# Scores per head on 32 array rows, thirty weight chunks unsplit, and one explicit list of steps per engine

**Profile.** The page is one execution under the profiler, slowest core; times in us unless marked ns, Lnnn a source line. Parts: engine busy times, 40 slices in busy tenths (PEclk is TensorE's granted clock), DMA queues, the critical chain, the costliest instruction groups (busy, mean ns, idle before and its releaser), DMA issues.

```text
span 289.8 us, 4651 instructions; the slowest of 8 cores (280.2 to 289.8 us)
## 1 busy us (share of the span) xinstructions
PE 239.0 (82%) x1408; PEld 201.4 (69%) x1408; DVE 211.4 (73%) x556; ACT 155.1 (54%) x422; POOL 110.2 (38%) x97
## 2 busy tenths in 40 slices
PE   0398198399995978999999999795977929999995
PEld 0297196276874845679998999684855619999894
DVE  4679479995888598578976956889475567888421
ACT  1754357575541399536465656154299356476210
POOL 8554145755269045379300000469055167000000
PEclk9999788768887588888888888868599986999999
DMA  7954983592158000034598885136600004788001
GB/s 179 292 152 120 240 197 94 155 218 64 38 156 209 37 0 2 0 98 134 135 280 233 251 224 175 38 126 186 149 12 2 0 11 135 191 249 216 0 2 72
DMA packets 25512, 36.76 MB, mean 127 GB/s; under 512 B 3088, under 2 KB 9488, under 8 KB 25488
## 3 DMA queue, kind: packets, MB, share of 16 engines
q1 hardware_dynamic: 25488, 36.47, 46.8%
HBM read 32.78 MB, written 0.52 MB: 115 GB/s over the span
## 4 chain that ended last, share of the span: by engine, by line
PE 52%; DVE 23%; DMA 9%; ACT 8%; issue 4%; POOL 2%; SPq 1%; DVEq 0%; ACTq 0%
PE p_bank L503 7%; PE p_bank L504 7%; PE p_bank L505 7%; PE s_bank L491 4%; DMA w_stage<-in_weights 4%; PE s_bank L493 4%; PE s_bank L496 4%; ACT probs L650 3%; PE p_bank L491 3%; PE p_bank L493 3%; PE p_bank L496 3%; DVE w_lo L738 3%; PE t_bank L551 3%; DVE probs L778 2%; DVE z L730 2%
## 5 line engine op out<-in xcount | busy, mean ns | idle before, releaser
L628 ACT ACTIVATE w_hi<-w_stage 128x512 fp32r<-128x512 f32 x112 | 67.2, 626 | 31.9 <-DMA w_stage<-in_weights 30.8
L896 POOL TENSOR_TENSOR w_lo<-w_stage,w_hi 128x512 fp32r<-128x512 f32 x38 | 53.5, 1425 | 21.6 <-ACT w_hi L628 21.6
L738 DVE TENSOR_TENSOR w_lo<-w_stage,w_hi 128x512 fp32r<-128x512 f32 x74 | 51.6, 731 | 2.1 <-ACT w_hi L628 2.1
L650 ACT ACTIVATE probs<-probs,mn 128x128 f32<-128x128 f32 x96 | 37.3, 394 | 10.6 <-DVE mn L778 10.6
L905 POOL TENSOR_TENSOR probs<-probs,rsum 128x512 f32<-128x512 f32 x24 | 25.5, 1070 | 39.3 <-DVE rsum L786 39.2
L918 POOL TENSOR_TENSOR rstd<-var_eps,minus_half 128x1 f32<-128x1 f32 x10 | 5.7, 576 | 68.3 <-DVE var_eps L721 68.3
L639 ACT ACTIVATE qk_tmp<-p_bank,cols 128x256 f32<-128x256 f32 x24 | 11.4, 474 | 35.8 <-PE p_bank L496 35.8
L850 DVE CAST qh_hi<-probs 128x256 fp32r<-128x256 f32 x32 | 11.5, 360 | 21.6 <-ACT probs L684 21.4
L503 PE MATMUL p_bank<-w_hi,qh_hi 128*128 128x512 f32 x64 | 26.7, 417 | 0.4 <-DVE qh_lo L852 0.4
L504 PE MATMUL p_bank<-w_lo,qh_hi 128*128 128x512 f32 x64 | 26.5, 414 | 0.0
L540 PE MATMUL s_bank<-k_diag,qh_hi 128*128 128x512 f32 x24 | 12.8, 535 | 16.3 <-DVE qh_lo L750 9.0
(11 more groups left out here) (78 smaller groups left out, 547.7 us busy)
## 6 DMA issues: line engine op xcount, KB each, us to landing
w_stage<-in_weights SPq DMA_DIRECT2D x112, 256.0 KB, 4.0
k_diag<-k_dense SPq DMA_DIRECT2D x48, 64.0 KB, 3.0
rows<-in_rows SPq DMA_DIRECT2D x8, 256.0 KB, 5.3
x<-in_x SPq DMA_DIRECT2D x2, 256.0 KB, 3.0
probs<-in_enc SPq DMA_DIRECT2D x1, 512.0 KB, 6.2
out<-x SPq DMA_DIRECT2D x2, 256.0 KB, 2.2
mask<-in_mask SPq DMA_DIRECT2D x1, 128.0 KB, 4.8
mask<-in_mask SPq DMA_DIRECT2D x1, 64.0 KB, 3.1
```

The lines of the kernel that those rows point to most:

```text
L628: nc.scalar.activation(w_hi[:, n % SLOTS, :], w_stage[:, n % STAGES, :], ACT.Copy)\
L650: e = nc.scalar.activation(part, part, ACT.Exp, bias=mn[:, t, j:j + 1], scale=-1.0, accum_out=sums[:, t, j:j + 1])
L738: nc.vector.tensor_tensor(w_lo[:, n % SLOTS, :], w_stage[:, n % STAGES, :], w_hi[:, n % SLOTS, :].bitcast(F32), ALU.subtract).then_inc(w_l ...
L896: nc.gpsimd.tensor_tensor(w_lo[:, n % SLOTS, :], w_stage[:, n % STAGES, :], w_hi[:, n % SLOTS, :].bitcast(F32), ALU.subtract)\
```

**Starting point.**

| what | value |
|---|---|
| median of 3 runs (lowest to highest) | 288.69 us (287.61 to 291.29) |
| profiled execution, slowest core (core 1): span | 289.8 us |
| busy: PE, PEld, DVE, ACT, POOL | 239.0, 201.4, 211.4, 155.1, 110.2 us |
| chain that ended last: PE, DVE, DMA, ACT, issue, POOL | 52%, 23%, 9%, 8%, 4%, 2% |
| ACT rounding of weights (L628), x112 | 67.2 us busy, 626 ns each |
| DVE low parts of weights (L738), x74 | 51.6 us busy, 731 ns each |
| POOL low parts of weights (L896), x38 | 53.5 us busy, 1425 ns each |
| PE unsplit fp32 128x128 transposes (L551), x96 | 17.1 us busy |
| mean granted clock of the core | 0.844 |

**Computes.**

```python
def attention(q, k, v, mask):                      # 16 heads of 32
    scores = jnp.einsum('bhqd,bhkd->bhqk', q, k) / jnp.sqrt(jnp.float32(HD))
    scores = scores * mask - 10000.0 * (1.0 - mask)
    probs = jax.nn.softmax(scores, axis=-1)
    return jnp.einsum('bhqk,bhkd->bhqd', probs, v)
# layer 0 (group 0: self attention, group 1: cross attention)
x = x + merge(attention(q, k, v of layernorm(x) @ w_qkv + b_qkv, ltor_mask)) @ w_ao + b_ao
x = x + merge(attention(q of layernorm(x) @ w_q, k, v of enc @ w_kv, cross_mask)) @ w_co + b_co
x = x + gelu(layernorm(x) @ w1 + b1) @ w2 + b2     # 512 -> 2048 -> 512
# layer 1 (group 2: cross attention with a mask of keys, then a second MLP of the same sizes)
```

**Change tried.** The kernel is rewritten around four lists, one for each compute engine, which name its steps in order; a step's number of arrivals on the semaphore of its kind is counted from the lists. What it does:

- Scores: each head is one unsplit fp32 matmul of 128 columns that contracts over the 32 array rows on which the head's queries and keys lie. Two such matmuls, of two tiles on different rows, make a step, and a step waits for the one before it on the same pair of tiles. `k_diag`, `k_dense`, its zeroing and its 48 placing DMAs are gone, and queries and keys are no longer split.
- Thirty of the 112 chunks (`WHOLE`: all 12 of Q, 8 of H, 8 of O, 2 of F) are not split: one fp32 matmul instead of three fp32r ones. The other 82 are split as before.
- Q, and the first four H chunks of each MLP, run as two products, one for each batch entry (`q`, `h`), 128 columns wide, so one batch entry can go ahead of the other.
- The eight PSUM banks are one pool, handed out in the order of the list; 14 slots for raw chunks and 14 for split ones in place of 6 and 16.
- The biases of V are added to the contexts instead of to V; the scale of the scores is in the masks; the weights are laid out in memory in the new order; part of the work on probabilities, layer norms and copies moves between ACT, DVE and POOL.
- One x, and the columns of parameters, are loaded through ACT's DMA queue; the result is stored in four halves instead of two wholes.

```diff
-PACE = {("K", 0): 1, ("K", 1): 2, ("K", 2): 1, ("Q", 0): 1, ("S", 0): 1, ("O", 1): 2, ("Z", 4): 1,
-        "V": 2, "H": 2, "F": 1, "G": 2}
-EARLY = 4
-STAGES = 6
-SLOTS = 16
-LEAD, LATE_LEAD = 11, 13
-LOAD_LAG = 2
-KEY_LAG = 1
-FIRST_OUT = 4
-FIRST_SUM = 5
-TURN_LAG = 4
-EXP_LAG = 1
-SUM_LAG = 2
+PE_ORDER = """
+Z.0.1.0 Z.0.1.1 Z.0.0.0 Z.0.0.1 q.0.1.0 q.0.0.1 q.0.0.2 q.0.1.2 q.0.0.0 K.0.0 K.0.1 q.0.0.3 q.0.1.1 S.0.0.0.0
+q.0.1.3 S.0.0.0.1 K.0.3 K.0.2 S.0.0.0.2 S.0.1.0.0 S.0.0.0.3 S.0.0.1.0 S.0.1.1.0 S.0.1.0.1 S.0.0.1.1 S.0.1.1.1
...
+H.1.4 H.1.15 H.1.10 H.1.12 H.1.14 H.1.13 F.1.1.2 h.1.1.1 h.1.1.0 F.1.0.14 F.1.0.2 F.1.1.3 H.1.9 H.1.8 F.1.0.4
+F.1.0.3 F.1.1.14 F.1.1.4 H.1.7 H.1.5 F.1.1.12 H.1.11 F.1.1.1 F.1.0.12 F.1.0.1 F.1.1.15 F.1.0.10 F.1.0.15 H.1.6
+F.1.0.9 F.1.1.10 F.1.1.9 F.1.1.8 F.1.0.8 F.1.1.11 F.1.1.7 F.1.0.11 F.1.1.6 F.1.0.7 F.1.1.5 F.1.0.5 F.1.0.6 F.1.0.0
...
+DVE_ORDER = """
+ST.0.1 ST.0.0 ZN.0.1 ZN.0.0 cw EZ.0.1.0 EZ.0.0.0 SH.0.1 SL.0.1 sK.0.0 SL.0.0 sK.0.1 EH.1 ms EL.1 Eq.0.0.0 EL.0
...
+WHOLE = """
+F.0.12 F.0.3 H.0.0 H.0.1 H.0.2 H.0.3 H.1.0 H.1.1 H.1.2 H.1.3 O.0.0 O.0.1 O.1.0 O.1.2 O.1.3 O.2.0 O.2.2 O.2.3 Q.0.0
+Q.0.1 Q.0.2 Q.0.3 Q.1.0 Q.1.1 Q.1.2 Q.1.3 Q.2.0 Q.2.1 Q.2.2 Q.2.3
+"""
+RAW_SLOTS = 14
+SPLIT_SLOTS = 14
+H_RAW = 6
+H_SLOTS = 6
 PROBS = 6
-S_BANKS, T_BANKS, P_BANKS = 3, 3, 2
-QK_RING, H_RING, H_TMP, ROWS_RING, PT_RING = 4, 6, 4, 3, 2
-
-
...
+SPLIT_LEAD = 6
+BANK_LAG = {'S': 5, 'T': 1, 'G': 2}
+SP_FIRST = 'x0 enc0 w0 w1 w2 w3 w4 w5 enc1 w6 masks w7 w8 w9'
+SP_LATER = {21: 'row4', 29: 'row0', 31: 'row3', 40: 'row1', 60: 'row2'}
...
+def slots_of(items, left_at, count):
+
+    held = [(-1, None)] * count
+    slot, before = {}, {}
+    for item in items:
+        k = min(range(count), key=lambda j: held[j][0])
+        slot[item], before[item] = k, held[k][1]
+        held[k] = (left_at(item), item)
+    return slot, before
+
+
+RAW_SLOT, RAW_BEFORE = slots_of(
+    CHUNKS, lambda c: LAST_AT[c] if c in WHOLE_CHUNKS else FIRST_AT[c] - SPLIT_LEAD, RAW_SLOTS)
+
+SPLIT_ORDER = [s[1:] for s in ORDERS["act"] if s[0] == "r"]
+W_SLOT, W_BEFORE = slots_of(SPLIT_ORDER, lambda c: LAST_AT[c], SPLIT_SLOTS)
+
...
+BANK, BANK_BEFORE = slots_of(FILLS, lambda f: FILL_END[f] + BANK_LAG.get(kind_of(f), 0), 8)
...
-            def place_keys(g, c):
-
-                sp.wait_ge(qk_lo_done, k_order(g, c))
-                if g:
-                    sp.wait_ge(s_full, TILES * (g - 1) + KC * (NB - 1) + c + 1)
-                else:
-                    sp.wait_ge(zeros_done, 2)
-                for j in range(HJ):
-                    part = slice(j * HD, (j + 1) * HD)
-                    sp.dma_start(k_diag[part, c, :, :, batch(j)].bitcast(F32),
-                                 k_dense[part, g % 2, c, :, :].bitcast(F32).rearrange("p e (b k) -> p e b k", b=NB))\
-                        .then_inc(k_placed[c], 16)
...
+            last_sums = [numbers(s)[1] for s in of_kind("dve", "RG") if numbers(s)[0] == 1]
+            for n, b in enumerate(last_sums):
+                for half in range(2):
+                    sp.wait_ge(halves_done, 2 * n + half + 1)
+                    part = slice(half * D // 2, (half + 1) * D // 2)
+                    sp.dma_start(out[b][:, part], x[:, b, part]).then_inc(stored, 16)
+            sp.wait_ge(stored, 16 * 2 * NB)
...
+            def take_bank(step):
+                for fill in fills_of(step):
+                    if FIRST_OF_FILL[fill] == step and BANK_BEFORE[fill] is not None:
+                        pe.wait_ge(*did(reader_of(BANK_BEFORE[fill])))
+
...
+            def columns(step, dst, kind, g, batches, chunk):
+
+                whole, hi, lo = sources(kind, g)
+                at = slice(batches[0] * S, (batches[-1] + 1) * S)
+                take_bank(step)
+                await_source(kind, g, batches, chunk in WHOLE_CHUNKS)
+                await_weights(chunk)
+                if chunk in WHOLE_CHUNKS:
+                    w = w_raw[:, RAW_SLOT[chunk], :]
+                    for c in range(KC):
+                        last = nc.tensor.matmul(dst, w[:, block(c)], whole[:, c, at], start=(c == 0), stop=(c == KC - 1))
+                else:
+                    n = W_SLOT[chunk]
+                    for c in range(KC):
+                        nc.tensor.matmul(dst, w_hi[:, n, block(c)], hi[:, c, at], start=(c == 0), stop=False)
+                    for c in range(KC):
+                        nc.tensor.matmul(dst, w_lo[:, n, block(c)], hi[:, c, at], start=False, stop=False)
+                    for c in range(KC):
+                        last = nc.tensor.matmul(dst, w_hi[:, n, block(c)], lo[:, c, at], start=False, stop=(c == KC - 1))
+                last.then_inc(signal(step), 1)
+
+            def row_product(step, dst, whole, hi, lo, chunk, first, final):
+
+                if chunk in WHOLE_CHUNKS:
+                    last = nc.tensor.matmul(dst, whole, w_raw[:, RAW_SLOT[chunk], :], start=first, stop=final)
+                else:
+                    n = W_SLOT[chunk]
+                    nc.tensor.matmul(dst, hi, w_hi[:, n, :], start=first, stop=False)
+                    nc.tensor.matmul(dst, hi, w_lo[:, n, :], start=False, stop=False)
+                    last = nc.tensor.matmul(dst, lo, w_hi[:, n, :], start=False, stop=final)
+                last.then_inc(signal(step), 1)
...
+            def batch_queries(step):
+                g, b, c = numbers(step)
+                at = c % 2 * S
+                columns(step, bank(fill_of(step))[:, at:at + S], "Q", g, [b], chunk_of(step))
...
             def scores(step):
-                _, g, i = step
-                b, c = divmod(i, KC)
-
-                pe.wait_ge(qk_lo_done, nth(QK, ("Q", g, c)))
-                pe.wait_ge(k_placed[c], 16 * HJ * (g + 1))
-                await_bank(S_FILLS, S_BANKS, s_taken, step)
-                dst = s_bank(step)
-                nc.tensor.matmul(dst[:], qh_hi[:, c, batch(b)], k_diag[:, c, 0, b, :], start=True, stop=False)
-                nc.tensor.matmul(dst[:], qh_lo[:, c, batch(b)], k_diag[:, c, 0, b, :], start=False, stop=False)
-                nc.tensor.matmul(dst[:], qh_hi[:, c, batch(b)], k_diag[:, c, 1, b, :], start=False, stop=True)\
-                    .then_inc(s_full, 1)
+
+                g, b, pair, r = numbers(step)
+                take_bank(step)
+                if r == 0:
+                    queries = name("Eq", g, b, pair)
+                    pe.wait_ge(*did(queries if queries in ENGINE_OF else name("EQ", g, pair)))
+                    pe.wait_ge(*did(name("EK", g, pair)))
+                else:
+                    pe.wait_ge(*did(name("S", g, b, pair, r - 1)))
+                for i in range(2):
+                    c = 2 * pair + i
+                    j = (r + c) % HJ
+                    part = slice(j * HD, (j + 1) * HD)
+                    last = nc.tensor.matmul(bank(name("S", g, b, c))[:, batch(j)], q[part, c, batch(b)],
+                                            k[part, g % 2, c, batch(b)], start=True, stop=True)
+                last.then_inc(signal(step), 1)
...
+            for step in ORDERS["pe"]:
+                doing[kind_of(step)](step)
...
+            def load_x(step):
+                b, = numbers(step)
+                act.dma_start(x[:, b, :], a["x"][b]).then_inc(x_loaded[b], 16)
...
+            def projected(step):
+                kind, n = step[1], numbers(step)
+                g, pair = n[0], n[-1]
+                pieces = [name(kind, *n[:-1], 2 * pair + i) for i in range(2)]
+                dve.wait_ge(*did(last_of(pieces)))
...
+                at, width = (batch(n[1]), S) if kind == "q" else (slice(0, TOK), TOK)
+                two = slice(2 * pair, 2 * pair + 2)
+                dst = k[:, g % 2, two, at] if kind == "K" else q[:, two, at]
+                first = COL[f"b{kind.lower()}{g}"] + 2 * pair
+                bias = cols[:, first:first + 2].unsqueeze(2).to_broadcast([P, 2, width])
+                nc.vector.tensor_tensor(dst, bank(name(kind, *n))[:, 0:2 * width].rearrange("p (c t) -> p c t", c=2),
+                                        bias, ALU.add).then_inc(signal(step), 1)
...
-            nc.vector.memset(k_diag[:, 0, :, :, :].bitcast(F32), 0.0).then_inc(zeros_done, 1)
...
-                last = nc.gpsimd.memset(k_diag[:, c, :, :, :].bitcast(F32), 0.0)
```

More of the change, by code:

```diff
@@ L84, in norm_turn @@
[L84 to L142, removed]
@@ new lines, in numbers, with name @@
+def numbers(step):
+    return tuple(int(n) for n in step.split(".")[1:])
+def name(kind, *n):
+    return ".".join([kind, *map(str, n)])
+AT = {e: {s: k for k, s in enumerate(order)} for e, order in ORDERS.items()}
+ENGINE_OF = {s: e for e, order in ORDERS.items() for s in order}
+COUNT, KINDS = {}, []
+for _e, _order in ORDERS.items():
+    _seen = {}
+    for _s in _order:
+        _seen[kind_of(_s)] = _seen.get(kind_of(_s), 0) + 1
+        COUNT[_s] = _seen[kind_of(_s)]
+    KINDS += [(_e, k) for k in _seen]
```

(117 more changed lines are left out.)

1098 lines of the change are left out of this document (562 added, 536 removed).

**Forecast.** The prediction took TensorE to bound both MLPs, with most of its idle time in waits elsewhere. From 288.7 us it took 21 off for waits, added 9 for unsplit matmuls and took 1 off for stores: about 276 us, range 263 to 289.

**Effect.** Run time went down by 15.5%.

The changed kernel takes 243.38 us (median of 4 executions, 241.98 to 262.17) against 288.15 us for the kernel before (median of 4, 286.58 to 291.29): a ratio of 0.8446, 95% interval 0.8391 to 0.8501. In one of the four, 262.17 us, the cores of one die ran at a granted clock of 0.82 to 0.89; it is left out of the ratio.

The account below looks back on a forecast made before the run.

Parts of the forecast that it names:

- Waits of TensorE, 21 us gained: TensorE's waits: 16.3 us for keys and queries less about 3, 5 of 14.5 for layer norms, 3 for other stalls.
- three waits of the slowest core, 30.8 us: TensorE's waits: 14.5 us for the layer norm, 9.0 for split queries, 7.3 for the placing of keys.
- No step for the clock: MLPs: granted clock quoted as 0.81 in the first and 1.00 in the second; the sum has no clock term.
- Unsplit products, bounded at 0 to 14 us and carried at 9: Thirty chunks trade three split matmuls for one unsplit: 0 to 0.48 us more each, 9 us carried in all.
- Scores without a difference: Scores: 72 steps of 512 columns, about 17 us, become 96 unsplit ones of 128 columns in pairs; no difference carried.
- Halved stores, 1 us saved: End of the kernel: storing the result in halves saves 1 us.
- "The MLPs, full already, gain nothing.": Both MLPs: TensorE already busy nearly throughout, so no gain and 1 to 2 us lost each, within the 9.
- The strongest way to the other side: Unsplit matmuls cost 14 us and more at reduced clock, fixed lists stall and waits only move: about 292 us.

**Why the prediction was right in direction and wrong in size.**

**The main cause is the order of the steps, together with the new operations.** With the new operations on the same engines but in the sequence of the kernel before, the kernel took 289.7 us, a ratio of 0.9986 to the kernel before; in the new sequence it takes 243.4 us. On core 1 of both, with the same matmul records, the 46 us are 17 us of idle time and 29 us of busy time. Of the latter about 9 us are score steps that wait for one another (0.52 us a step in sequence, 0.34 us when two pairs of tiles alternate; an estimate), and about 20 us are left for a lower clock (0.90 against 1.00). That the clock costs time of this size is shown separately: matmuls that only filled TensorE's waits in the old sequence, 22.6 us of them, raised the mean clock of the eight cores from 0.90 to 0.96 and lengthened busy time by only 11.5 us, by 6.1 on the core where the clock rose most. Not shown is what the new sequence would be worth with the old operations: that kernel was not run, and the old sequence ran with the numbers of slots chosen for the new one.

**The unsplit products carry a part of it.** With the eight unsplit chunks of the output projections split again and the new order kept, the kernel took 261.0 us in the better of two versions: TensorE idled for 34.6 us on the slowest core, against 18.9 on core 1 of the changed kernel, and 10.3 us of that stood directly ahead of the split products. Twenty of the thirty unsplit chunks, of Q and H, have a second reason, which the prediction didn't see. They are computed for one batch entry at a time, and a split matmul of 128 columns takes 0.11 us where one of 256 takes 0.12, as the old sequence with every chunk split showed (346.5 us). Done for each batch entry apart, a chunk of these costs 1.88 us unsplit and about 2.7 us split (estimate). So the unsplit form is dearer than what the kernel before did, and cheaper than splitting in the new arrangement. In the old order the new scores alone brought nothing: 291.6 us, ratio 1.0063, as 13 us of idle time came back as 17 us of slower busy time.

The prediction forecast 276 us, in a range of 263 to 289, by a gain of 21 us on waits against a loss of 9 us of TensorE work. Point by point:

- *Waits of TensorE, 21 us gained.* This step failed first. On ordinary cores (7 before, 1 after) idle time fell by 39.6 us, from 58.5 to 18.9. For keys and queries the prediction took 13 us, and 16.1 went; for the layer norms it took 5, and 11.2 went; for all other stalls it took 3, and 12.3 went, 8.7 of them the waits for probabilities in the softmax. It had read three waits of the slowest core, 30.8 us; the softmax stood in none of them, as its 11.5 us are thirteen short waits in two rows.
- *No step for the clock.* This step failed as well, by a term put at nothing. The prediction quoted 0.81 and 1.00 for the MLPs and then left the clock out of its sum. The mean clock was 0.94 on core 7 before and is 1.00 on core 1 after. The cause of one such loss is shown by a run with four stalls of 5.3 to 10.0 us added: the clock falls to its 1.2 GHz level in the stall and stays there for 3 to 7 us of work. The four cost 10 us of busy time on the mean of the cores. In the attentions of the old order no stall of that length is needed: over 20 us of the second one the mean clock was 0.57, though TensorE was busy for 17.2 us of them. The Trainium skill, "TensorE: Matmul & The Clock Gate", Part 1, has two levels, 1.2 and 2.4 GHz, and says that "activity releases the throttle"; the traces agree where work is dense or absent, 0.50 after stalls and 1.00 in filled stretches, while in that attention a high busy share did not release it.
- *Unsplit products, bounded at 0 to 14 us and carried at 9.* The sum took too little, the bounds held. A Q chunk takes 1.88 us for both batch entries in place of 1.44, an O chunk 1.78 in place of 1.38, so thirty chunks add about 13 us.
- *Scores without a difference.* Nearly so in the new order: a tile takes 0.68 us (two steps of 0.34) against 0.7 to 0.8 us for the three split matmuls on core 7 before, a gain of some 2 us. In the old order it is a loss, 1.04 us a tile. The price hangs on the order, which the prediction didn't see.
- *Halved stores, 1 us saved.* From the last step of VectorE to the end it is 2.5 us on core 7 before and 2.3 us on core 1 after, so hardly anything.
- *"The MLPs, full already, gain nothing."* A stretch of 30 us in the first MLP was 29.2 us busy before and 29.8 us after on the slowest cores; on ordinary ones (7 before, 1 after) 27.7 and 29.3 us, so it was not quite full there and a little was gained in waits. The clock of 0.81 that the prediction read in it belonged to two of its eight cores; on core 7 it was 1.00 before the change too, and so the rise to 1.00 is no gain of the change.
- *The strongest way to the other side*, stalls of fixed lists and a reduced clock, about 292 us, is close to what the old order with the new operations gives, 289.7 us. Against the kernel before it idles for 22.6 us less and is busy for 23.1 us more. The lists of the changed kernel avoid it: after the start, no wait in them is longer than 1.8 us.

The sum between core 7 before and core 1 after: 39.6 us less idle time, about 13 us more for unsplit products, 2 us less for scores, and the rest of the 45.5 us, about 17 us, through the clock. The last term is what is left over and was not measured by itself.

Not settled: how much of the order's gain is due to the batch entries following one another, and how much to projections put between the softmax's steps; neither was tried alone. The common pool of banks, the slots and the sharing of work among the side engines were the same in both sequences, and what they are worth in the new one was not tried.

**What to carry to other kernels.**

Sum TensorE's idle time over its whole span, on a core at the ordinary clock, before pricing a change that reorders work; a list of the longest waits misses the many short ones. Read the mean clock there too, and check on a second core whether a low one belongs to the kernel. An operation's price depends on its neighbours and its width: dependent small matmuls in a row pay their chain, narrow split products cost nearly as much as wide ones, and a stretch of gaps and light matmuls can hold the clock at half, so put dense independent products between them. A dearer matmul that needs no preparation can be the better one where the next stage waits for it.

**What was unexpected in the hardware.**

- At a mean clock of 0.57, TensorE was 86% busy (17.2 of 20 us) in the second attention of the old order. A high busy share in a row does not tell that the clock is full.
- After a stall of 5.3 us the half level lasted 3.7 us into dense work, and after one of 10.0 us about 7 us.
- Split matmuls of 128 columns took 0.11 us each at full clock, those of 256 columns 0.12 us.
- The Trainium skill, "TensorE: Matmul & The Clock Gate", Part 1, advises to budget 1.95 GHz, 0.81 of full speed, for sustained dense matmuls on all cores. Cores 0 and 1 of the kernel before had such stretches (0.81 from 120 to 180 us), the other six had none. In the profiled execution of the changed kernel all eight cores had mean clocks of 0.978 to 1.000 with TensorE busy for 92% of the span. So by this measurement the budget is not a certainty.
- Unsplit fp32 matmuls over 32 array rows ran at 0.34 us for two, with two records each, when independent steps alternated, and at 0.52 us when each step waited for the one before it.
